# Last layer of a graph network: softplus as one function, Gaussians from adjacency rows, groups in pairs, program unrolled

**Trace summary.** The page is one execution under the profiler, slowest core; times in us unless marked ns, Lnnn a source line. Parts: engine busy times, 40 slices in busy tenths (PEclk is TensorE's granted clock), DMA queues, the critical chain, the costliest instruction groups (busy, mean ns, idle before and its releaser), DMA issues. The chain is left out here.

```text
span 4478.3 us, 92241 instructions
## 1 busy us (share of the span) xinstructions
PE 4161.4 (93%) x27042; PEld 2904.3 (65%) x27042; DVE 3743.2 (84%) x4932; ACT 3057.1 (68%) x4202; POOL 2937.5 (66%) x2245
## 2 busy tenths in 40 slices
PE   7877776699999999999999999999999999999994
PEld 6777764466666666666666666666666666666662
DVE  5345558699999999999999999999999999999986
ACT  3333334477777777777777777777777777777771
POOL 2268884566666666666666666666666666666660
PEclk9965558799999999999999999999999999999996
DMA  3011110444444444444444444444444444444441
GB/s 89 0 28 41 42 40 7 131 161 160 160 161 159 164 161 161 160 159 161 160 161 160 163 161 160 160 159 161 161 161 159 164 161 161 160 160 160 161 141 38
DMA packets 287428, 601.86 MB, mean 134 GB/s; under 512 B 112928, under 2 KB 151968, under 8 KB 287264
## 3 DMA queue, kind: packets, MB, share of 16 engines
q1 hardware_dynamic: 286800, 599.88, 39.6%
q10 hardware_dynamic: 592, 1.58, 0.1%
HBM read 569.91 MB, written 31.46 MB: 134 GB/s over the span
## 5 line engine op out<-in xcount | busy, mean ns | idle before, releaser
L1036 POOL TENSOR_TENSOR big<-big,adj_t 128x1024 f32<-128x1024 f32 x1024 | 2426.2, 2369 | 1079.5 <-DVE big L1082 1079.4
L1008 PE MATMUL l_ps_y<-big,adj_t 128*128 128x128 f32 x16384 | 2102.1, 282 | 0.0
L1008 PEld LDWEIGHTS l_ps_y<-big,adj_t 128*128 128x128 f32 x16384 | 1907.3, 192 | 231.8 <-issue 231.8
L1047 ACT ACTIVATE big<-l_ps_v,col 128x1024 f32<-128x1024 f32 x1024 | 1141.8, 1115 | 459.9 <-PE l_ps_v L979 459.9
L1077 DVE SCALAR_TENSOR_TENSOR big<-l_ps_v,b_ln,big 128x1024 f32<-128x1024 f32 x1024 | 1314.2, 1283 | 26.5 <-ACT big L1056 1.1
L1056 ACT ACTIVATE big<-big 128x1024 f32<-128x1024 f32 x1024 | 1084.1, 1059 | 305.5 <-DVE big L1082 305.5
L1089 DVE TENSOR_TENSOR adj_t<-l_ps_rf,wt 128x1024 f32<-128x1024 f32 x1024 | 1247.0, 1218 | 0.0
L979 PE MATMUL l_ps_v<-big,w 64*128 64x512 f32 x4096 | 1160.0, 643 | 4.2 <-ACT big L1053 4.2
L1082 DVE TENSOR_SCALAR big<-big 128x1024 f32<-128x1024 f32 x1024 | 710.2, 694 | 254.4 <-ACT big L1047 248.4
L1053 ACT ACTIVATE big<-l_ps_e 128x512 f32<-128x512 f32 x1024 | 604.6, 590 | 5.6 <-PE l_ps_e L988 5.6
L988 PEld LDWEIGHTS l_ps_e<-big,half 18*128 18x128 bf16 x1024 | 92.5, 90 | 790.0 <-issue 778.6
(11 more groups left out here) (146 smaller groups left out, 2748.9 us busy)
## 6 DMA issues: line engine op xcount, KB each, us to landing
adj_t<-a_rows_dram SPq DMA_DIRECT2D x1024, 512.0 KB, 3.6
e_parts_dram<-gru_cut SPq DMA_DIRECT2D x64, 256.0 KB, 2.6
big<-e_parts_dram SPq DMA_DIRECT2D x1024, 16.0 KB
adj_parts_dram<-l3p_cut SPq DMA_DIRECT2D x96, 64.0 KB, 1.6
big<-adj_parts_dram SPq DMA_DIRECT2D x256, 24.0 KB
a_rows_dram<-big SPq DMA_DIRECT2D x32, 128.0 KB, 1.8
out_dram<-x_all SPq DMA_DIRECT2D x16, 256.0 KB, 2.3
wt<-in_weights_dram ACTq DMA_DIRECT2D x1, 1088.0 KB, 5.1
```

The source lines that it names most:

```text
L1008: last = nc.tensor.matmul(ps_y[:, 0:P], ws[:, u, c], ha[:, u, c], start=s == 0 and j == 0, stop=s == GPB - 1 and j == ROWS - 1)
L1036: nc.gpsimd.tensor_tensor(ha[:, u, :], h[:, u, :], a2[:, u, :], ALU.mult).then_inc(ha_ok, 1)
L1047: nc.scalar.activation(ex[:, u, :], ps_v[:, u, :], ACT.Exp, bias=col[:, C_B1:C_B1 + 1]).then_inc(ev_ok, 1)
```

**Starting point.**

| what | value |
|---|---|
| profiled execution, its own time / its span | 4480.06 / 4478.3 us |
| busy PE, DVE, ACT, POOL (whole span) | 4161.4 (93%), 3743.2 (84%), 3057.1 (68%), 2937.5 (66%) us |
| 1000 to 2000 us: busy PE, DVE, ACT, POOL; granted clock; DMA share; GB/s | 995.3, 914.5, 782.2, 696.6 us; 1.00; 0.46; 161 |
| 2000 to 3000 us: groups done | 294 |
| main loop, VectorE per group: STT into h, cap, W2 multiply | 1283, 694, 1218 ns |
| 300 to 360 us (GRU): DVE, POOL busy; granted clock; MATMUL instructions | 32.2, 53.3 us; 0.50; 192 (10 a step) |
| GRU, one step at 399.85 and the next: om product on VectorE | 0.23, then 0.47 us |
| 4400 us to the end | 78 us |

**Task.**

```python
# r = x, e = A = adj: (64, 128, 128)
offsets = linspace(0.0, 5.0, 64);  coeff = -0.5 / width**2
def ssp(x): return softplus(x) - log(2)
diff = e[:, :, :, None] - offsets
g = exp(coeff * diff * diff)                    # (64, 128, 128, 64)
h = ssp(einsum('bijg,fg->bijf', g, W1) + b1)    # (64, 128, 128, 128)
Wf = einsum('bijf,gf->bijg', h, W2) + b2
rf = einsum('bjd,fd->bjf', r, Wa)
y = einsum('bjf,bijf->bif', rf, Wf * A**2)
y = ssp(einsum('bif,df->bid', y, Wd1) + bd1)
y = einsum('bid,ed->bie', y, Wd2) + bd2
x = layernorm(x + y)
```

**Change tried.** In the last layer a group of 8 rows becomes half of a pair of 16. The adjacency rows themselves are laid by DMA on 64 + 64 partitions (two DMAs a pair, 256 KB each), and ScalarE makes the Gaussians with Square and Exp, 1024 columns a pair each, two pairs one after the other on every second step. The bf16 exponent rows, their product on TensorE, their cutting on GpSimd in the GRU phase and their stores and loads are gone. Softplus is one ScalarE activation a group, written to ha. VectorE subtracts log 2 and multiplies by the squared adjacency in one operation, in place; the cap, the Ln, the STT into h and the GpSimd product are gone. TensorE does, a pair: rf spread, two first products, rf spread, two outer products; the rf rows now lie among zero rows of 64 partitions instead of 3. The squared adjacency is loaded 16 rows at a time (1 MB), and both it and the Gaussians have four slots. All loops of all engines are unrolled in the program. Part of the diff, with most of the removed lines of the last layer left out:

```diff
 def run_steps(eng, total, lags, body, ring=2):
-    for k in range(min(2 * ring, total)):
-        body(k, k % ring, lambda lag: k - lag >= 0)
-    if total > 2 * ring:
-        with eng.Fori(2, total // ring) as i:
-            for u in range(ring):
-                body(ring * i + u, u, lambda lag: True)
-    for k in range(total, total + lags):
+    for k in range(total + lags):
         body(k, k % ring, lambda lag: 0 <= k - lag < total)
...
-            e_u, e_rest, e_sq, e_re = (tmp("e_" + n, [P, P]) for n in ("u", "rest", "sq", "re"))
-            cut = tmp("cut", [P, 2, E_PARTS, P], BF16)
...
+                for t in range(P):
                     body(t, t % 2, None)
-                with pe.Fori(2, P // 2 - 1) as i:
-                    for u in range(2):
-                        body(2 * i + u, u, None)
-                for t in range(P - 2, P):
-                    body(t, t % 2, None)
-            @block.sync
-            def _(sp):
-                for c in range(B):
-                    u = c % 2
-                    sp.wait_ge(cut_step, 9 * (c + 1))
-                    sp.dma_start(e_parts[c].rearrange("t j i -> j t i"), cut[:, u, :, :]).then_inc(cut_out[u], 16)
-                for u in range(2):
-                    sp.wait_ge(cut_out[u], 16 * (B // 2))
...
-        FIRST, RF, SOFT, H, OUT = 1, 2, 2, 3, 4
...
+        AHEAD, OUT = 2, 3
+        AB, AG = 4, 4
+        WS = 4
         with ExitStack() as cx, nc.Block() as block:
...
+            gauss = big[:, 4096:8192].rearrange("p (u c) -> p u c", u=AG)
+            ha, ws = (big[:, 2 * B * P + n * 4096:2 * B * P + (n + 1) * 4096].rearrange("p (u c) -> p u c", u=WS) for n in range(2))
+            a2 = adj_t[:, 0:AB * PAIR_ROWS * P].rearrange("p (u c) -> p u c", u=AB)
             ps_v = cx.enter_context(nc.psum_tensor("l3_ps_v", [P, 2, 1024], F32))
             ps_rf = cx.enter_context(nc.psum_tensor("l3_ps_rf", [P, 1024], F32))
             ps_y = cx.enter_context(nc.psum_tensor("l3_ps_y", [P, 512], F32))
...
+            (sq_ok, g_ok, v_mm, sp_ok, rf_mm, ws_ok, ha_ok, y_mm, y_ev) = (
                 cx.enter_context(nc.semaphore("l3_" + n))
...
+                def load_adj(b, s):
+                    r = b * PPG + s
+                    if is_later(r, AG):
+                        sp.wait_ge(v_mm, 2 * (r - AG) + 2)
+                    src = rows_of(adjt, b)[s * PAIR_ROWS:(s + 1) * PAIR_ROWS]
+                    for side in range(2):
+                        sp.dma_start(gauss[side * NG:(side + 1) * NG, s % AG, :].rearrange("p (j i) -> p j i", i=P),
+                                     src[side * ROWS:(side + 1) * ROWS].partition_broadcast(NG)).then_inc(g_in[s % AG], 16)
...
+                    src = rows_of(a2_rows, b)[s * PAIR_ROWS:(s + 1) * PAIR_ROWS]
+                    sp.dma_start(a2[:, s % AB, :].rearrange("p (j i) -> p j i", i=P),
+                                 src.partition_broadcast(P)).then_inc(a2_in[s % AB], 16)
...
+                def first(s, r, u):
+                    if u == 0:
+                        pe.wait_ge(g_ok, r + 1)
+                    if is_later(r, 1):
+                        pe.wait_ge(sp_ok, 2 * r + u - 1)
                     for side in range(2):
                         half_p = slice(side * NG, (side + 1) * NG)
...
+                        last = nc.tensor.matmul(ps_v[:, u, side * 512:(side + 1) * 512], w1[half_p, :],
+                                                gauss[half_p, s % AG, u * 512:(u + 1) * 512], start=True, stop=True)
                     last.then_inc(v_mm, 1)
...
+                def rf_spread(b, s, k, u):
+                    if s % HPAIRS == 0 and u == 0:
+                        pe.wait_ge(rf_in[s // HPAIRS], (b + 1) * 32)
                     if is_later(k, 1):
                         pe.wait_ge(ws_ok, k)
...
+                    for side in range(2):
+                        half_p = slice(side * NG, (side + 1) * NG)
+                        c0 = s % HPAIRS * 1024 + u * 512
+                        last = nc.tensor.matmul(ps_rf[:, side * 512:(side + 1) * 512], pick[half_p, :],
+                                                rf_ring[half_p, s // HPAIRS, c0:c0 + 512], start=True, stop=True)
                     last.then_inc(rf_mm, 1)
...
                     if live(OUT):
...
+                        c, r, k = back(b, s, OUT)
+                        rf_spread(c, r, 2 * k + 1, 1)
+                    if live(AHEAD):
+                        c, r, k = back(b, s, AHEAD)
+                        for u in range(2):
+                            first(r, k, u)
+                        rf_spread(c, r, 2 * k, 0)
+                    if live(OUT):
+                        c, r, k = back(b, s, OUT)
+                        for u in range(2):
+                            outer(c, r, 2 * k + u, u)
+                all_pairs(pe, step)
             @block.scalar
             def _(act):
+                def gaussians(b, s, live):
+                    pairs = [back(b, s, 0), back(b, s + 1, 0)]
+                    for c, r, k in pairs:
+                        act.wait_ge(g_in[r % AG], c * (32 * (PPG // AG)) + 32 * (r // AG + 1))
+                        nc.scalar.activation(gauss[:, r % AG, :], gauss[:, r % AG, :], ACT.Square,
+                                             bias=col[:, C_NOFF:C_NOFF + 1]).then_inc(sq_ok, 1)
+                    for c, r, k in pairs:
+                        act.wait_ge(sq_ok, k + 1)
+                        nc.scalar.activation(gauss[:, r % AG, :], gauss[:, r % AG, :], ACT.Exp, scale=coeff).then_inc(g_ok, 1)
                 def step(b, s, live):
...
+                    if live(AHEAD):
+                        c, r, k = back(b, s, AHEAD)
+                        for u in range(2):
+                            act.wait_ge(v_mm, 2 * k + u + 1)
+                            if is_later(k, WS // 2):
+                                act.wait_ge(y_mm, 2 * k + u - WS + 1)
+                            nc.scalar.activation(ha[:, (2 * r + u) % WS, :], ps_v[:, u, :], ACT.Softplus,
+                                                 bias=col[:, C_B1:C_B1 + 1]).then_inc(sp_ok, 1)
+                    if s % 2 == 0 and live(0):
+                        gaussians(b, s, live)
+                all_pairs(act, step)
...
+                def build_w2(k, w):
+                    dve.wait_ge(rf_mm, k + 1)
+                    if is_later(k, WS):
+                        dve.wait_ge(y_mm, k - WS + 1)
+                    nc.vector.tensor_tensor(ws[:, w, :].rearrange("p (j f) -> p j f", f=P),
+                                            ps_rf[:, :].rearrange("p (j f) -> p j f", f=P), w2_rows, ALU.mult).then_inc(ws_ok, 1)
+                def weigh(c, r, k, u):
+                    w = (2 * r + u) % WS
+                    if u == 0:
+                        dve.wait_ge(a2_in[r % AB], c * (16 * (PPG // AB)) + 16 * (r // AB + 1))
+                    dve.wait_ge(sp_ok, 2 * k + u + 1)
+                    sides = a2[:, r % AB, :].rearrange("p (h g c) -> p h g c", h=2, g=2)[:, :, u, :]
+                    dst = ha[:, w, :].rearrange("p (h c) -> p h c", h=2)
+                    nc.vector.scalar_tensor_tensor(dst, dst, -LN2, sides, ALU.add, ALU.mult).then_inc(ha_ok, 1)
                 def step(b, s, live):
...
+                    if live(OUT):
+                        c, r, k = back(b, s, OUT)
+                        if r == 0 and is_later(c, 1):
+                            evacuate(c - 1)
+                        build_w2(2 * k + 1, (2 * r + 1) % WS)
+                        weigh(c, r, k, 1)
+                    if live(AHEAD):
+                        c, r, k = back(b, s, AHEAD)
+                        build_w2(2 * k, 2 * r % WS)
+                        weigh(c, r, k, 0)
+                all_pairs(dve, step)
...
+                for c in range(CHUNKS):
+                    u = c % 2
+                    act.wait_ge(d_mm, c + 1)
+                    if c >= 2:
+                        act.wait_ge(s_ok, c - 1)
+                    nc.scalar.activation(soft[:, u, :], ps_d[:, u, :], ACT.Softplus, bias=col[:, C_BD1:C_BD1 + 1]).then_inc(sp_ok, 1)
```

More of the change, by code:

```diff
@@ L18 @@
 DEG_EPS = 1e-6
[L19 to L30, removed]
 (W0T, WIR, WIZ, WIM, WXR, WXZ, WXM, WHR, WHZ, WHM, THETA, WAT, W2T, WD1T, WD2T, IDENT, OFFD) = range(17)
@@ L39 @@
 ROWS = 8
-HALF = ROWS // 2
-GPB = P // ROWS
+PAIR_ROWS = 2 * ROWS
+PPG = P // PAIR_ROWS
+HPAIRS = PPG // 2
 def is_later(k, d):
@@ L87, in build @@
         row = sb("row", [P, 6, P])
-        half = sb("half", [E_ROWS, P], BF16)
-        ones_bf = sb("ones_bf", [P, P], BF16)
+        pick = sb("pick", [P, P], BF16)
         b_gate = sb("b_gate", [P, 2])
-        b1_ln2 = sb("b1_ln2", [P, 1])
-        bd1_ln2 = sb("bd1_ln2", [P, 1])
         deg = sb("deg", [P, 2, B])
@@ L574, in _ @@
[L574 to L602, removed]
-                    nc.gpsimd.tensor_copy(part[RE_1], e_re[:, :]).then_inc(cut_step, 1)
-                    pool.wait_ge(cut_step, done + 6)
```

(141 more changed lines are left out.)

148 lines of the change are left out of this document (23 added, 125 removed).

**Outcome.** New time over old: 0.9301, so faster.

The changed kernel took 4165.97 us (median of 4 runs, 4144.2 to 4201.65) against 4483.18 us before: a ratio of 0.9301, with a 95% interval of 0.9235 to 0.9366, or 317 us less.

What follows compares the result with a forecast made beforehand. The prediction took TensorE to bound the last layer's main loop, with ScalarE nearly as full. From 4481 us it took 360 for TensorE, gave back 40 for ScalarE and took 30 for GRU and unrolling: about 4130 us, range 3990 to 4330.

Steps and rivals of the forecast that it cites:

- the main loop 320 us: Main loop of the last layer: 360 us saved on TensorE less 40 us given back.
- the rest 30 us: Outside the main loop: some 25 us from 128 GRU steps and a few more from unrolling.
- the 360 us expected of TensorE: Main loop: a group falls from 3.40 to 3.05 us, about 0.35 us saved on each of 1024.
- the 40 us given back for ScalarE: Main loop: with two ps_v buffers, the 6.8 us block of Gaussians and loads sometimes holds TensorE, 40 us.
- The way to 4910 us: Main loop: dearer softplus and four table loads make ScalarE bind, 7.7 us a pair; slower by over 0.2% had chance 0.09.
- one change a pair against one a group: TensorE in the main loop: changes kind once a pair instead of once a group; about 6.1 us a pair.
- DMA ... a share of roughly 0.75, and should keep up: Main loop transfers: DMA carries half as much again, busy share roughly 0.75, with no time added.
- The GRU term: GRU phase: GpSimd work beside VectorE disappears, some 25 us saved over 128 steps.

**Why the prediction held, and where its steps failed.**

The forecast of 4130 us (3990 to 4330) was met by 4166 us, but the parts of its sum were off in both directions: it gave the main loop 320 us and the rest 30 us, and the loop gave 206 us and the rest 106. That they came to nearly the same time is luck: the transfers, which had no term, cost 191 us, while the loop without them was 41 us better than the 360 us expected of TensorE, the 40 us given back for ScalarE were not needed, and the rest of the kernel gave 76 us more than expected. The way to 4910 us (a softplus of 1.5 us and four table loads in two pairs) did not come about: the softplus took 1.11 us, and there were two loads in two pairs, 512 in all.

**Main cause, the changes between tile shapes on TensorE.** Before the change the main loop was bound by TensorE, as said, and I expected a pair of groups to fall from 6.73 to about 6.1 us; undisturbed it fell to 6.02. I counted one change a pair against one a group. In fact, before, a pair went six times from one tile shape to another (64 rows, then the 3-row spread, then 128 rows, twice); after, the rf spread has the 64-row shape of the first products and everything of one shape stands together, so there are two. Putting the order alone back to first, outer, first, outer, with four changes, took the undisturbed pair to 6.42 us and the changed kernel from 4166.0 to 4354.5 us. That is 188 of the 317 us gained, 185 of them in the main loop, where with the old order all the rest of the change was worth 21 us. If the remaining 0.31 us to 6.73 are the other two changes, which no run put back, a change cost 0.16 to 0.20 us. With the adjacency loads cut to an eighth, so that the transfers did not bind, the old order cost 379 us (4353.6 against 3974.8 us): the late transfers hide half of what the change of order is worth. The Trainium skill, "TensorEngine Tiling (Array Packing)", Key Properties, says that going to another tiling mode, not just another tile, drains TensorE; the traces agree in that each change of row tiling took time, with these numbers. Part of what the old order costs is waiting: its mean pair was 6.76 us and not 6.42, and its trace has first products waiting for ScalarE and outer products for VectorE in every second pair.

**Taking out the exponent product was worth nothing by itself.** The prediction counted its removal as a reason for TensorE's shorter pair. With the product left out of the kernel before, a group still took 3.36 us and the kernel 4494.1 us against 4484.0. It had run at the same time as the rf spread, on other rows of the array. The trace of the kernel before showed that in advance: the record of the product starts at 2505.74 us and lasts 0.38 us, and that of the two rf spreads is

```profile
2505.74 0.39 PE L996 MATMUL l_ps_rf<-big,ones_bf 3*128 3x512 bf16 x2
```

Put back into the changed kernel ahead of each rf spread, where nothing ran beside it, it cost 375 us (from 3974.8 to 4350.1 us, both with the adjacency loads cut to an eighth). That is as slow as the old order without the product (4353.6 us), so with that product in it the new order brought nothing. The new order with the product beside a 3-row spread was not tried.

**The step that failed: "DMA ... a share of roughly 0.75, and should keep up".** I scaled the busy share, 0.46, with the bytes. The changed loop needs 1.59 MB in 6.02 us (235.4 MB for 148 pairs, counted with TensorE's order put back), 264 GB/s, and over 1000 us gets 247 at a share of 0.98; a load of 256 KB took 6.9 us to land and one of 1 MB 12.5 us. 1.59 MB at 250 GB/s are 6.36 us, against 6.43 measured. Taking 0.46 or 0.52 MB out of a pair, from the adjacency or the squared adjacency, gave 3974.8 and 3975.5 us with TensorE busy throughout. So the transfers cost 191 us, nearly half of the 401 us by which the main loop got shorter in the first of those runs (3487.1 to 3086.5 us). The share did not grow in proportion to the rate: it was 0.46 at 161 GB/s before the change, and in the changed kernel and its variants 0.54 at 188, 0.63 at 177, 0.75 at 235 and 0.98 at 247 GB/s.

**The term for ScalarE (40 us given back for the block of Gaussians and two table loads) was zero** while data arrive: in those two runs TensorE never stopped, with ScalarE busy for 903 us of 1000. With the softplus of the main loop replaced by an Exp, and so without the 512 table loads, but with all bytes, the kernel took 4148.3 us (4097.0 to 4170.2), against 4144.2 to 4201.7 us: no gain clear of the scatter. The trace has each load as 1283 ns, and Exp starts 20 ns behind it. The Trainium skill, "ScalarE: Activation LUTs", What ACT_TABLE_LOAD costs, gives the same 1283 ns and a drain of about 1.38 us beside it, for every switch; this trace does not show the drain: Square ended at 2502.67 us, the load ran from 2502.68 to 2503.96 and Exp began at 2503.98. By this measurement a load cost 1.28 us here.

**The GRU term was too small: 42 us and not 25.** The mechanism was right. With 640 GpSimd products put beside the unrolled GRU, VectorE's product of two SBUF tensors took 412 ns instead of 225, and the phase 412 us instead of 357, with the loops unrolled as they are. In the kernel before, the same product took 352 ns on average beside GpSimd's cutting (300 to 600 us):

```profile
L508 DVE TENSOR_TENSOR gru_om<-gru_omz,gru_m 128x64 f32<-128x64 f32 x95 | 33.4, 352 | 3.3
```

Its five two-input operations a step took 0.44 us more than after the change (352, 330, 332, 259 and 284 ns, against 219 to 225 each), and a step was 0.33 us longer. GpSimd's work is enough to explain the gain; a share of the unrolling is not excluded, since GpSimd worked beside every step before, but none is needed. The Trainium skill, "SBUF — State Buffer", SBUF: two separate sides, says that VectorE operations with two SBUF inputs and GpSimd operations that read SBUF lock each other out for a whole instruction. The traces agree in part: three operations with two SBUF inputs went to 412, 416 and 391 ns, the scalar_tensor_tensor with an input in PSUM stayed at 284 ns, but two others with two SBUF inputs stayed at 226 ns, which no run here explains.

**What was not forecast: 49 us behind the main loop.** There the softplus had been a chain of Exp, cap, Ln and add-and-max that went back and forth between ScalarE and VectorE, with the next chunk behind it. Two neighbouring chunks on TensorE, from the timelines of the kernel before and of the changed one:

```profile
4378.68 1.16 PE L1124 MATMUL l3e_ps_o<-wt,l3e_s 128*128 128x128 f32 x8 [2.50 <-DVE l3e_s L1160]
...
4383.73 2.08 PE L1124 MATMUL l3e_ps_o<-wt,l3e_s 128*128 128x128 f32 x8 [2.50 <-DVE l3e_s L1160]
```
```profile
4113.26 1.13 PE L1012 MATMUL l3e_ps_o<-wt,l3e_s 128*128 128x128 f32 x8 [0.44 <-DVE l3e_t L1038]
...
4115.70 1.13 PE L1012 MATMUL l3e_ps_o<-wt,l3e_s 128*128 128x128 f32 x8 [0.44 <-DVE l3e_t L1038]
```

This chunk took 5.05 us and takes 2.44 us. From the first of the 16 chunks to the last, the starts of these products span 80.9 us before and 35.8 us after (4368.2 to 4449.1 and 4102.7 to 4138.5 us), 45 of the 49 us. This is read from the traces; no run put it back alone. A part may be TensorE's clock: over these stretches the granted clock was 0.74 before and 1.00 after, and what that share is was not separated. Another 14 us between GRU and main loop and 2 us ahead of the GRU were not pursued.

**What to carry to other kernels.**

On a TensorE-bound loop count the changes between tile shapes before counting columns: group products of one shape, and give small products the row tiling of their neighbours. A small product that runs beside others on free rows can be free, as here, and then removing it gains nothing unless it stands in the way of such grouping. When work is moved into DMA, divide bytes by the time of the loop as it will be and compare with the highest rate that has been seen, since the busy share did not grow in proportion here.

**What was not expected of the hardware.**

- Loads that repeat rows onto 64 or 128 partitions, all from one queue, topped out near 250 GB/s on average over 1000 us (247 and 250 GB/s at shares of 0.98 and 0.99).
- A bf16 product of 18 rows by 512 columns cost 0 us beside two 3-row products on other rows, and 0.37 us (375 us over 1024) ahead of two 64-row ones, its further changes of shape included.
- Two further changes of shape a pair lengthened the undisturbed pair by 0.40 us, but the mean pair by 0.74 us (6.02 to 6.76), where the trace also shows TensorE waiting for the two engines that feed it.
